# A ViT block on one core: reciprocals in PSUM, weight rounding in four steps, and the output projection between the halves of the plain scores

**Trace summary.** One profiled execution on the slowest core, in us unless ns is written; L12 is line 12 of the kernel. 1 busy time (PEld: TensorE's weight loads), 2 busy tenths in 40 slices (PEclk: granted clock), 3 DMA queues, 4 the chain that ended last, 5 costly groups with the idle time before them and its releaser, 6 DMA issues. The chain is left out here.

```text
span 338.9 us, 7962 instructions
## 1 busy us (share of the span) xinstructions
PE 294.4 (87%) x3050; PEld 238.4 (70%) x3050; DVE 266.1 (79%) x573; ACT 173.0 (51%) x287; POOL 216.2 (64%) x276
## 2 busy tenths in 40 slices
PE   6899995999999999899999999999999999535552
PEld 3768784878788779788787887798898777323331
DVE  2656589489789799797897897996886766679995
ACT  4368571555763774575566647735733743034420
POOL 4546944577867967966787679678574565235551
PEclk9899797799999999999999999997996999955555
DMA  7720020020020020110200200200000000001114
GB/s 245 218 62 26 16 69 2 0 82 2 2 81 4 0 82 3 40 44 2 82 0 2 82 3 2 81 2 2 0 4 2 0 2 2 0 2 55 55 54 125
DMA packets 7887, 13.03 MB, mean 38 GB/s; under 512 B 1309, under 2 KB 4138, under 8 KB 7850
## 3 DMA queue, kind: packets, MB, share of 16 engines
q1 hardware_dynamic: 7850, 12.53, 12.6%
HBM read 10.10 MB, written 2.42 MB: 37 GB/s over the span
## 5 line engine op out<-in xcount | busy, mean ns | idle before, releaser
L859 POOL TENSOR_TENSOR probs_low<-probs,probs_high 111x888 f16<-111x888 f32 (+1 forms) x44 | 80.2, 1841 | 14.2 <-ACT probs_high L689 14.2
L986 DVE TENSOR_REDUCE row_max<-scores 111x8 f32<-111x888 f32 (+1 forms) x44 | 45.3, 1047 | 7.2 <-PE scores L507 7.2
L820 POOL TENSOR_TENSOR var_eps<-mean_var,eps_col 111x1 f32<-111x1 f32 (+1 forms) x44 | 8.9, 202 | 61.8 <-DVE mean_var L1000 37.3
L689 ACT ACTIVATE probs<-scores 111x888 f32<-111x888 f32 (+1 forms) x44 | 39.6, 899 | 11.3 <-PE scores L474 11.3
L689 ACT ACTIVATE probs_high<-scores 111x888 f16<-111x888 f32 (+1 forms) x44 | 39.6, 901 | 0.0
L361 PE MATMUL bank<-w_tok_high,x_high 128*111 128x256 f32 (+1 forms) x120 | 36.1, 301 | 0.6 <-DVE h L946 0.5
L361 PE MATMUL bank<-w_tok_low,x_high 128*111 128x256 f32 (+1 forms) x120 | 34.6, 288 | 0.0
L361 PE MATMUL bank<-w_tok_high,x_low 128*111 128x256 f32 (+1 forms) x120 | 34.4, 286 | 0.0
L1019 DVE TENSOR_REDUCE weighted<-bank 111x68 f32<-111x204 f32 (+1 forms) x88 | 27.4, 362 | 8.0 <-PE bank L398 8.0
L837 POOL TENSOR_TENSOR x_low<-x_sb,x_high 128x666 fp32r<-128x666 f32 (+1 forms) x20 | 31.4, 1574 | 2.8 <-ACT x_high L624 2.8
L676 ACT ACTIVATE attn_high<-bank 128x222 fp32r<-128x222 f32 (+1 forms) x22 | 7.7, 350 | 41.8 <-PE bank L445 41.7
(11 more groups left out here) (142 smaller groups left out, 867.1 us busy)
## 6 DMA issues: line engine op xcount, KB each, us to landing
x_sb<-x_groups SPq DMA_DIRECT2D x22, 333.0 KB, 2.9
out<-h SPq DMA_DIRECT2D x10, 192.0 KB
w_tok_sb<-w_tok SPq DMA_DIRECT2D x2, 384.0 KB, 4.3
out<-h SPq DMA_DIRECT2D x10, 30.0 KB
w_k_sb<-w_k SPq DMA_DIRECT2D x1, 256.0 KB, 7.8
w_q_sb<-w_q SPq DMA_DIRECT2D x1, 256.0 KB, 7.9
w_v_sb<-w_v SPq DMA_DIRECT2D x1, 256.0 KB, 8.2
w_ffn_sb<-w_ffn SPq DMA_DIRECT2D x1, 256.0 KB, 7.4
```

The source lines that it names most:

```text
L689: ins = act.activation(dst[:, :, 0:n].rearrange("p (j s) t -> p j s t", j=2), scores[b][0:n, :, 0:4 * ROWS].rearrange("p j (s t) -> p j s ...
L859: pool.tensor_tensor(slots_of(probs_low, b, n), probs[0:n, part, 0:n], slots_of(probs_high, b, n), ALU.subtract).then_inc(probs_low_ready, 1)
L986: dve.tensor_reduce(row_max[0:n, b * 8:(b + 1) * 8].rearrange("p (j s) -> p j s", j=2), scores[b][0:n, :, 0:4 * ROWS].rearrange("p j (s t) ...
```

**Old kernel.**

| | before |
|---|---|
| median of 3 runs | 343.43 us (342.71 to 345.56) |
| the profiled execution: its own time, its span | 340.66 us, 338.9 us |
| PE (TensorE) busy | 294.4 us (87%) |
| PEld (TensorE weight load) busy | 238.4 us (70%) |
| DVE (VectorE) busy | 266.1 us (79%) |
| POOL (GpSimd) busy | 216.2 us (64%) |
| ACT (ScalarE) busy | 173.0 us (51%) |

**Computes.**

```python
h = tok(x, W, b)                                  # patches @ W.T + b + positions
h = concatenate([cls_tok, h], axis=1)             # (64, 37, 256)
h = h + attn(layernorm(h), W_key, W_query, W_value, W_proj)
h = h + ffn(layernorm(h), weight, bias)

def attn(x, ...):                                 # 16 heads of 16
    k, q, v = proj(W_key), proj(W_query), proj(W_value)
    scores = where(causal, q @ k.T * hd ** -0.5, -inf)
    return (softmax(scores) @ v) @ W_proj.T * 256 ** -0.5

def ffn(x, weight, bias):
    w_fp8, w_scale = quant_fp8(weight)            # scale by the largest value, round to e4m3
    x_fp8, x_scale = quant_fp8(x)
    return bfloat16((x_fp8 @ w_fp8.T) * (x_scale * w_scale) + bias)
```

**Change tried.** The reciprocals of the softmax sums are written to unused columns of a PSUM bank instead of an SBUF tile, and the division becomes a plain multiplication with them. The key work of VectorE is parted into the parity products and the split into high and low parts, with the second layer normalization between the two. The output projection is issued between the two halves of the plain scores, and the addition to h comes after the first maxima. The rounding of the FFN weights, which was one piece in step 1, is spread over steps 2, 4, 6 and 8.

```diff
+        def inverse_sums(n):
+            return bank[0][0:n, 448:448 + HEADS]
...
 # TensorE, plain_scores
                 for b in range(2):
+                    if b == 1 and runs(g, -2):
+                        output_projection(g - 2)
                     if b == 1 and isinstance(g, int) and g == 1:
                         keep_busy(bank[1], AWAIT_EXP)
                     wait(pe, exp_done, 2 * g - 1 + b)
...
 # TensorE, step
                 if runs(i, 1):
                     values(i + 1, 1 - p)
-                if runs(i, -1):
+                if not runs(i, 1) and runs(i, -1):
                     output_projection(i - 1)
...
 # VectorE
-            def split_keys(g, pair):
+            def parity_keys(g):
                 dve.wait_ge(k_done, groups(g + 2))
                 wait(dve, scores_done, 2 * g)
-                wait(dve, shifted_done, 2 * g - 4)
                 for e in range(2):
                     ins = dve.tensor_scalar(k_parity[...], both_halves(bank[2]),
                                             parity_sb[:, e:e + 1], None, ALU.mult)
                 ins.then_inc(k_parity_ready, 2)
+
+            def split_keys(g, pair):
+                wait(dve, shifted_done, 2 * g - 4)
                 dve.tensor_copy(k_high[pair][:, :, :, :], both_halves(bank[2])).then_inc(k_high_ready, 2)
                 dve.wait_ge(k_high_ready, groups(g + 2))
                 dve.tensor_tensor(k_low[pair][:, :, :, :], both_halves(bank[2]), k_high[pair][...], ALU.subtract)
...
-                dve.reciprocal(inv_sum[0:n, :], weighted[0:n, :, HEAD:VW]...)
+                dve.reciprocal(inverse_sums(n), weighted[0:n, :, HEAD:VW]...)
...
-                dve.scalar_tensor_tensor(out=attn[0:n, :, :], in0=weighted[0:n, :, 0:HEAD], scalar=1.0,
-                                         in1=inv_sum[0:n, :]....to_broadcast([n, HEADS, HEAD]),
-                                         op0=ALU.mult, op1=ALU.mult).then_inc(attn_ready, 1)
+                dve.tensor_tensor(attn[0:n, :, :], weighted[0:n, :, 0:HEAD],
+                                  inverse_sums(n)....to_broadcast([n, HEADS, HEAD]),
+                                  ALU.mult).then_inc(attn_ready, 1)
...
 # VectorE, step (odd)
                     if runs(i, 1):
-                        split_keys(i + 1, (q + 1) % 4 // 2)
+                        parity_keys(i + 1)
                     if runs(i, -2):
                         second_layernorm(i - 2)
+                    if runs(i, 1):
+                        split_keys(i + 1, (q + 1) % 4 // 2)
                 if isinstance(i, int) and i in inside:
                     inside[i]()
+                if runs(i, 1):
+                    if p == 1 and i > 0:
+                        rest_of_values(i + 1, 0)
+                    maxima(i + 1, 0)
                 if runs(i, -1):
                     add_attention(i - 1)
                 if runs(i, 1):
                     if p == 0 or i < 0:
-                        maxima(i + 1, 0)
                         rest_of_values(i + 1, 1 - p)
-                    else:
-                        rest_of_values(i + 1, 0)
-                        maxima(i + 1, 0)
                     maxima(i + 1, 1)
...
-            inside = {0: scale_weights, 1: quantize_weights}
+            inside = {0: scale_weights, 2: weight_exponents, 4: weight_magic, 6: weight_sums, 8: round_weights}
```

More of the change, by code:

```diff
@@ L148, in vit_block @@
         weighted = sb("weighted", [ROWS, HEADS, VW])
-        inv_sum = sb("inv_sum", [ROWS, HEADS])
         attn = sb("attn", [ROWS, HEADS, HEAD])
@@ L959, in first_low_patches @@
                                   ALU.subtract).then_inc(x_first_low_ready, 1)
-            def split_keys(g, pair):
+            def parity_keys(g):
                 dve.wait_ge(k_done, groups(g + 2))
                 wait(dve, scores_done, 2 * g)
-                wait(dve, shifted_done, 2 * g - 4)
-                src = both_halves(bank[2])
                 for e in range(2):
-                    ins = dve.tensor_scalar(k_parity[:, :, :, e, :].rearrange("p g c t -> p c g t"), src,
+                    ins = dve.tensor_scalar(k_parity[:, :, :, e, :].rearrange("p g c t -> p c g t"), both_halves(bank[2]),
                                             parity_sb[:, e:e + 1], None, ALU.mult)
                 ins.then_inc(k_parity_ready, 2)
-                dve.tensor_copy(k_high[pair][:, :, :, :], src).then_inc(k_high_ready, 2)
+            def split_keys(g, pair):
+                wait(dve, shifted_done, 2 * g - 4)
+                dve.tensor_copy(k_high[pair][:, :, :, :], both_halves(bank[2])).then_inc(k_high_ready, 2)
                 dve.wait_ge(k_high_ready, groups(g + 2))
-                dve.tensor_tensor(k_low[pair][:, :, :, :], src, k_high[pair][:, :, :, :].bitcast(F32), ALU.subtract).then_inc(k_copied, 2)
+                dve.tensor_tensor(k_low[pair][:, :, :, :], both_halves(bank[2]), k_high[pair][:, :, :, :].bitcast(F32),
+                                  ALU.subtract).then_inc(k_copied, 2)
             def rest_of_values(g, p):
@@ L1024, in invert_sums @@
                 dve.wait_ge(pv_summed, 2 * g + 2)
-                dve.reciprocal(inv_sum[0:n, :], weighted[0:n, :, HEAD:VW].rearrange("p h d -> p (h d)")).then_inc(sum_inverted, 1)
+                dve.reciprocal(inverse_sums(n), weighted[0:n, :, HEAD:VW].rearrange("p h d -> p (h d)")).then_inc(sum_inverted, 1)
             def divide(g):
@@ L1031, in divide @@
                 wait(dve, t2_done, g)
-                dve.scalar_tensor_tensor(out=attn[0:n, :, :], in0=weighted[0:n, :, 0:HEAD], scalar=1.0,
-                                         in1=inv_sum[0:n, :].rearrange("p (h o) -> p h o", o=1).to_broadcast([n, HEADS, HEAD]),
-                                         op0=ALU.mult, op1=ALU.mult).then_inc(attn_ready, 1)
+                dve.tensor_tensor(attn[0:n, :, :], weighted[0:n, :, 0:HEAD],
+                                  inverse_sums(n).rearrange("p (h o) -> p h o", o=1).to_broadcast([n, HEADS, HEAD]),
+                                  ALU.mult).then_inc(attn_ready, 1)
             def step(i, q):
@@ L1166, in scale_weights, with weight_exponents, weight_magic, weight_sums @@
                 dve.tensor_scalar(w_t[:, :], w_t[:, :], -FP8_MAX, None, ALU.max).then_inc(w_step, 1)
-            def quantize_weights():
+            def weight_exponents():
                 dve.wait_ge(w_step, 2)
                 fp8_exponent(w_magic[:, :], w_t[:, :], w_step)
+            def weight_magic():
                 dve.wait_ge(w_step, 3)
                 fp8_magic(w_magic[:, :], w_step)
+            def weight_sums():
                 dve.wait_ge(w_step, 4)
                 dve.tensor_tensor(w_sum[:, :], w_t[:, :], w_magic[:, :], ALU.add).then_inc(w_step, 1)
+            def round_weights():
                 dve.wait_ge(w_step, 5)
```

**Effect.** New time over old: 0.9489, so faster.

| | before | after |
|---|---|---|
| median | 344.5 us (4 runs, 342.71 to 345.96) | 327.15 us (4 runs, 324.7 to 328.25) |
| ratio, 95% interval | | 0.9489 (0.9413 to 0.9565) |
| profiled execution: its time, its span | 340.66, 338.9 us | 327.12, 325.3 us |
| PE busy | 294.4 us (87%) | 288.0 us (89%) |
| DVE busy | 266.1 us (79%) | 246.2 us (76%) |

The profiled execution of before (340.66 us) was shorter than the other four, so the two traces differ by only 13.6 us; the remaining 3.8 us of the medians lie in executions of which there is no trace.

A forecast was written before the change was run, and what follows sets the result against it. TensorE was taken to bound the first pass, gaining only where it idles or runs slowly. 6.6 - 1.5 + 4 gave about 9 us off 343.4, so 334 us, between 328 and 340.

The forecast's parts named there:

- TensorE sets the pace, and loses most where VectorE rounds the weights in one piece: First pass, step 1: TensorE's waiting and lost clock cost 6.6 us, nearly all removable by moving the weight operations.
- each moved operation costs 0.4 us in its new step: Weight rounding's new steps: 1.5 us given back in all, since each operation still stands ahead of a maximum.
- the division is worth about 4 us: Softmax division: with reciprocals in PSUM always about 0.42 us, removing TensorE's 4.3 us of waits; gain about 4 us.
- I count nothing for it: Projection between the plain-score halves: changes order, not amount, of TensorE's work; first maxima some 0.8 us earlier, no gain counted.
- The rival that the earlier plain scores would wait for the exponentials: Every step: exponential waits and maxima delayed by moved operations eat the 9 us, ending near 344 us; no separate chance given.

**Why the prediction was right and wrong.**

The measured time, 327.15 us against 344.5, came from three places, and the prediction had the first two. The main cause is the spreading of the weight rounding: done alone it took the kernel from 343.08 to 332.6 us (ratio 0.9689, 0.9624 to 0.9754), about 10.7 of the 17.35 us. Two steps of the prediction failed. It gave that part 5.1 us (6.6 less 1.5), and most of the shortfall lies there; and it gave the new order nothing, which measured 2.2 us alone. In both it counted the lost clock of TensorE in one place only.

**That TensorE sets the pace, and loses most where VectorE rounds the weights in one piece: right.** In the trace of before it stood still for 3.22 us there and then ran at 1.2 GHz from about 55.9 to 62.7 us. In the kernel after, the clock is 1.00 and TensorE is busy 11.93 of 12 us between 48 and 60 us. The loss was put at 6.6 us (2.8 us of it as lost clock on work, where 7.99 x 0.17 + 11.78 x 0.11 is nearer 2.7). From the first division to the third, the kernel after is 7.07 us faster, and with the rounding alone moved it is 7.35 us faster.

**That each moved operation costs 0.4 us in its new step, 1.5 us in all, with no gain behind that stage: this step failed.** The operations cost nothing: two groups take 22.79 to 22.82 us in the changed kernel where an operation was moved in, and 22.79 to 22.81 us right behind. The durations of 1.5 to 2.1 us were those of a place where GpSimd runs long subtractions. In the new place the operations end before such a subtraction starts and take 0.42 to 0.68 us, and VectorE still waits 0.82 us for the plain scores after the first of them. The forecast took the position in the list (ahead of a maximum) for a cost without asking whether VectorE waits there anyway. For the stage this turned 7 us into 5.1. The rest of the 10.7 us is known in part. The traces of the kernel before and of the kernel with the rounding alone moved differ by 8.2 us: 7.35 us in the stage, 0.97 us from the third division to the sixteenth (two of the slow divisions became short), 1.40 us in the last six intervals (a drop of the clock was 3.4 us long instead of 6.8), less 1.54 us ahead of the first division. What the medians show beyond that was not traced. Whether four steps are needed, or one other place would do, was not tested.

**That the division is worth about 4 us: right.** It took up to 1571 ns while GpSimd subtracted SBUF tiles, ending 0.29 us after GpSimd in one traced step. With the reciprocals in PSUM it takes 391 to 420 ns everywhere, and TensorE's waits of 0.67 us are gone. Done alone, this part measured 337.72 us (ratio 0.9847, 0.9784 to 0.991), about 5.2 us. From the third division to the sixteenth the kernel after is 4.03 us faster, but that this equals the forecast is in part luck: without a drop of the clock the reciprocals alone save 0.87 us in two groups and the new order takes 0.28 us of it back, and in the trace of the reciprocals alone, where the clock dropped three times, the same stretch gains only 1.03 us.

The Trainium skill, SBUF — State Buffer, section "SBUF: two separate sides", says that VectorE with two SBUF inputs and a GpSimd operation that reads SBUF exclude each other for whole instructions. The traces agree: 1571 ns with both operands in SBUF, at most 420 ns with one of them in PSUM. The instruction changed in the same edit, from SCALAR_TENSOR_TENSOR to TENSOR_TENSOR. No run separates the two, but the last weight operation, a TENSOR_TENSOR with both operands in SBUF, took 1.49 us beside GpSimd's subtractions and 0.68 us in its new place, so the instruction alone does not explain it.

**"I count nothing for it", said of the new order, and with it the clock of the rest of the first pass: this is the second step that failed.** The amount of TensorE's work is indeed unchanged. But the prediction looked for lost clock only in step 1, while the kernel before also ran at 1.2 GHz from about 233 to 237 and from 257 to 264 us. TensorE had no long wait there; it was busy 11.79 of 12 us between 252 and 264 us at a clock of 0.72. The kernel after keeps 1.00, and the last six division intervals take 61.83 instead of 66.01 us, 4.18 us less.

How far the order is behind this could be settled only in part:
- All four traced kernels with the whole old order (before, weight rounding alone, reciprocals alone, and the changed kernel with the order put back) drop the clock in the same two late steps. None of the three traces with the whole new order does (two of the changed kernel, one of the order alone; the last fell from 123 to 133 and from 198 to 208 us instead). With the old order put back, groups 15 to 21 take 64.27 us, 2.4 us more than in the changed kernel. Most of the rest of the 4.18 us is the length of the second drop in before, 7 us there and 3.5 us in the others.
- The order has a price: two groups without a drop take 22.53 us in the old order and 22.81 us in the new one, because TensorE's key matmuls wait 0.27 us for ScalarE's copy of the layer norms.
- The net is small. Alone the order gave 0.9935 (0.9895 to 0.9975), about 2.2 us. With the old order put back in the changed kernel the time was 328.76 us (327.52 to 330.18), against 327.15 us (324.7 to 328.25), and the intervals of their ratios to before overlap, so its worth there is not resolved. Why the clock falls in the one order and not in the other stays open.

**The rival that the earlier plain scores would wait for the exponentials, and that the clock would fall behind each moved operation: did not occur.** TensorE waits for the exponentials 0.5 us in the whole kernel after, as before, and the clock stays at 1.00 in the steps with moved operations.

By parts measured alone, 10.7 + 5.2 + 2.2 = 18.1 us, against 17.35 measured together; within the intervals they add up. The move of the layer normalization shortens it from 1.40 to 0.41 us in odd steps, but two groups take 22.55 us with the long form and 22.53 us with the short one: VectorE saves time there that nobody waits for.

**What to carry to other kernels.**

Charge a moved operation with what its new neighbours cost it: look up whether the other engine that slows it is active there, and whether its own engine stands idle behind it. Read the clock row over the whole span, since a stretch at half clock with a fully busy engine shows in no list of waits, and a change of order or pace elsewhere can remove it or bring it in. Move the two ends of a dependence together: with the projection in its old place and only the addition late, the shortest of six runs took 336.04 us (median 341.52), against a median of 327.61 with both moved.

**What the runs showed of the hardware.**

- Short waits of TensorE went together with falls of the clock in one kernel and not in another. With the projection ahead of the plain scores and only the addition late, TensorE waits about 0.54 us ahead of the transposes in nine even steps (4.8 us in all). In the profiled execution, its longest, the clock fell to 1.2 GHz at or soon behind seven of them. Its six runs took 336.04 to 346.38 us, against 325.98 to 329.13 us for the changed kernel beside it. The Trainium skill, TensorE: Matmul & The Clock Gate, section "A second HAM failure mode: psum-queue depth-cycling", tells of a kernel whose small idle times between groups of matmuls made the clock alternate; the seven falls agree with that. The first kernel does not show it: TensorE waited 0.67 to 0.68 us for the division in six odd steps between 97 and 215 us, and the clock stayed at 1.00 from 72 to 228 us. So the waits alone do not decide it, and that they are the cause of the longer time is not shown.
- The clock also dropped in steps with no wait listed: with the reciprocals alone, which removed TensorE's waits of 0.67 us, it fell in three even steps (at 92.9, 116.8 and 140.7 us) where the kernel before had kept it. What distinguishes such steps from their like was not found.
